# The last chunk of a two-layer attention kernel: its output work in one piece or in two halves

**Trace summary.** The page is one execution under the profiler, slowest core; times in us unless marked ns, Lnnn a source line. Parts: engine busy times, 40 slices in busy tenths (PEclk is TensorE's granted clock), DMA queues, the critical chain, the costliest instruction groups (busy, mean ns, idle before and its releaser), DMA issues.

```text
span 668.9 us, 23714 instructions
## 1 busy us (share of the span) xinstructions
PE 605.7 (91%) x9754; PEld 439.3 (66%) x9754; DVE 471.1 (70%) x1253; ACT 328.2 (49%) x655; POOL 209.6 (31%) x323
## 2 busy tenths in 40 slices
PE   4625989999999899999999999999999999999995
PEld 2413767776767577667676676677767776777774
DVE  5833868878788868778777686767576767676752
ACT  4512768868687867554453323432343234323360
POOL 6411535545455534233332102211221122112010
PEclk9957889989899989999999999999999999999997
DMA  7997797997988977777566574557456745574311
GB/s 178 234 189 165 169 235 184 243 240 192 242 213 210 241 181 210 188 181 194 165 172 170 139 189 128 122 154 189 133 134 149 202 122 140 145 182 131 61 36 32
DMA packets 152055, 113.45 MB, mean 170 GB/s; under 512 B 26060, under 2 KB 142732, under 8 KB 148876
## 3 DMA queue, kind: packets, MB, share of 16 engines
q1 hardware_dynamic: 151540, 111.89, 65.9%
q10 hardware_dynamic: 408, 0.05, 0.1%
HBM read 64.05 MB, written 46.14 MB: 165 GB/s over the span
## 4 chain that ended last, share of the span: by engine, by line
PE 64%; SPq 12%; DMA 10%; issue 5%; DVE 3%; ACT 3%; POOL 3%; DVEq 0%; ACTq 0%; POOLq 0%
PE ps_s L1085 15%; PE ps_av L1119 8%; PE ps_s L1105 6%; SPq L330 5%; DMA q_parts_dram<-qpart 5%; PE ps_a L1024 5%; PE ps_a L1025 4%; DMA qst<-q_parts_dram 4%; SPq L366 3%; PE ps_a L1053 3%; PE ps_a L1068 3%; PE ps_a L1020 3%; PE ps_a L1047 2%; PE ps_a L1014 2%; PE ps_a L1054 2%
## 5 line engine op out<-in xcount | busy, mean ns | idle before, releaser
L638 ACT ACTIVATE prob<-ps_s 128x512 f32<-128x512 f32 x256 | 144.2, 598 | 116.3 <-PE ps_s L1105 115.1
L783 DVE TENSOR_REDUCE mx<-ps_s 128x8 f32<-128x512 f32 x256 | 164.8, 686 | 34.6 <-PE ps_s L1085 32.2
L1085 PE MATMUL ps_s<-kbd,qst 96*64 96x128 bf16 x2048 | 142.4, 293 | 31.1 <-DMA qst<-q_parts_dram 23.6
L1085 PEld LDWEIGHTS ps_s<-kbd,qst 96*64 96x64 bf16 x2048 | 104.6, 125 | 72.6 <-issue 36.6
L1105 PEld LDWEIGHTS ps_s<-qst,kbd 102*128 102x128 bf16 x2048 | 85.8, 118 | 33.6 <-issue 28.9
L1105 PE MATMUL ps_s<-qst,kbd 102*128 102x64 bf16 x2048 | 92.1, 199 | 1.0 <-issue 0.4
L458 POOL CAST qpart<-q_rest 128x512 bf16<-128x512 f32 x32 | 19.6, 611 | 225.5 <-DVE q_rest L761 225.5
L1119 PE MATMUL ps_av<-prob,vbd 128*18 128x64 f32 x4096 | 82.2, 222 | 8.2 <-ACT prob L638 8.1
L1119 PEld LDWEIGHTS ps_av<-prob,vbd 128*18 128x18 f32 x4096 | 60.4, 98 | 43.0 <-ACT prob L638 20.1
L813 DVE TENSOR_TENSOR att<-ps_av,rden 64x128 f32<-64x128 f32 x256 | 73.9, 289 | 4.8
L645 ACT COPY av_sb<-ps_av 128x512 f32<-128x512 f32 x64 | 37.6, 587 | 63.3 <-PE ps_av L1119 62.9
(11 more groups left out here) (125 smaller groups left out, 911.7 us busy)
## 6 DMA issues: line engine op xcount, KB each, us to landing
kbd<-k_parts_dram SPq DMA_DIRECT2D x64, 384.0 KB, 5.9
qst<-q_parts_dram SPq DMA_DIRECT2D x192, 128.0 KB, 3.4
k_parts_dram<-kpart SPq DMA_DIRECT2D x32, 384.0 KB, 3.0
q_parts_dram<-qpart SPq DMA_DIRECT2D x32, 384.0 KB, 3.4
k_parts_dram<-kpart SPq DMA_DIRECT2D x32, 256.0 KB, 3.2
x<-in_x_dram SPq DMA_DIRECT2D x16, 256.0 KB, 4.5
ctx_sb<-in_ctx_dram SPq DMA_DIRECT2D x16, 256.0 KB, 5.0
k_parts_dram<-kpart SPq DMA_DIRECT2D x32, 128.0 KB, 4.1
```

What stands on the lines that cost most here:

```text
L638: nc.scalar.activation(prob[n % 4].rearrange("p h t -> p (h t)"), s2[n % 2][:], ACT.Exp).then_inc(exp_ok, 1)
L783: nc.vector.tensor_reduce(mx[:, 2 * g:2 * g + 2, :].rearrange("q b (g p) -> q g b p", p=NP)[:, :, :, p], s1[unit % 2][:].rearrange("q (g b ...
L1085: last = nc.tensor.matmul(s1[unit % 2][S * a:S * a + S, 128 * j:128 * j + 128], qst[c.r][0:ROWS, h, p, :], kbd[c.r][0:ROWS, h, :, p], star ...
```

**Old kernel.**

| what | value |
|---|---|
| time, median of 3 runs | 669.19 us (669.18 to 669.6) |
| the profiled execution's own time | 670.67 us |
| its span | 668.9 us |
| TensorE matmul busy | 605.7 us, 91% |
| VectorE busy | 471.1 us, 70% |
| ScalarE busy | 328.2 us, 49% |
| chain that ended last | PE 64%, SPq 12%, DMA 10%, issue 5%, DVE 3%, ACT 3%, POOL 3% |
| `av_sb<-ps_av 128x512` copy on ScalarE (L645) | 587 ns, mean of 64 |
| `mxT<-ps_s 96x256` copy on ScalarE (L623), the last one | 0.37 us |
| `out_dram<-ctx_sb` store of 256 KB (L358), issue to landing in the last 29 us | 2.3 us median |

**Reference program.**

```python
x = x + xattn(layernorm(x), ctx, ctx, Wq, Wk, Wv)          # layer 0, relu on q, k, v
h = layernorm(x)
gates, top_idx = softmax/top_k of relu(h.mean(1) @ gw1.T + gb1) @ gw2.T + gb2
def _svd_moe(x, Wm, U, S, V, b, idx, gates):
    main = jnp.einsum('bsd,od->bso', x, Wm)
    xv = jnp.einsum('bsd,bkrd->bksr', x, V[idx])
    xvs = xv * S[idx][:, :, None, :]
    eo = jnp.einsum('bksr,bkor->bkso', xvs, U[idx])
    return main + jnp.einsum('bkso,bk->bso', eo, gates) + b
q, k, v = (_svd_moe(h, ...) for each)
attn = softmax(einsum('bhsd,bhtd->bhst', q * SCALE, k))
x = x + _svd_moe(einsum('bhst,bhtd->bhsd', attn, v), oWm, oU, oS, oV, ob, top_idx, gates)
```

**Change tried.** The last chunk's turn, copy, ranks, scales, outputs, sum and store go in two halves of two pairs. The first half's turn stands ahead of the last two units of products with the values, and its ranks behind them; in the last step the second couple's turn of the products then comes ahead of the outputs of the chunk before, and the first half's outputs behind those. The second half stands behind the loop. The halves have banks of their own (`pa[0]`, `s1[0]`), and the turned result, the scaled ranks and the residual lie in buffers that are no longer used (`cT[0]`, `xvs["v"]`, `xn[1]`). The residual of the last chunk no longer waits for the result of the chunk before. The output goes out in two stores.

```diff
--- before.py
+++ after.py
@@ -205,6 +205,8 @@
         xv_ok = {p: sem("xv_ok_" + p) for p in "qkvo"}
         aT_ps, aT_ok, o_ps, o_ok, xo_ok = sem("aT_ps"), sem("aT_ok"), sem("o_ps"), sem("o_ok"), sem("xo_ok")
         g_pe, g_act, g_dve = sem("g_pe"), sem("g_act"), sem("g_dve")
+        e_aT, e_aT_ok, e_xv, e_xv_ok, e_o, e_xo, e_out = (
+            sem("e_aT"), sem("e_aT_ok"), sem("e_xv"), sem("e_xv_ok"), sem("e_o"), sem("e_xo"), sem("e_out"))
 
         block = st.enter_context(nc.Block())
 
@@ -237,6 +239,11 @@
 
         STEPS = [Step(g) for g in range(2 * NC)]
         LAST = Chunk(2 * NC - 1)
+        last_bank = (pa[0], s1[0])
+        last_attT, last_xv, last_xo = cT[0], xvs["v"], xn[1]
+
+        def half_cols(couple):
+            return slice(256 * couple, 256 * couple + 256)
 
         @block.sync
         def _(sp):
@@ -412,9 +419,12 @@
                     store_z(s.done)
                 if of(s.done, 1):
                     store(s.done)
-            store(LAST)
+            for couple in range(2):
+                sp.wait_ge(e_out, couple + 1)
+                pairs = slice(2 * couple, 2 * couple + 2)
+                sp.dma_start(o_d[:, LAST.c * NP:LAST.c * NP + NP, :][:, pairs], osb[LAST.k][:, pairs, :]).then_inc(d_out[LAST.k], 16)
             for k in range(2):
-                sp.wait_ge(d_out[k], 16 * NC // 2)
+                sp.wait_ge(d_out[k], 16 * NC // 2 + (16 if k == LAST.k else 0))
 
         @block.gpsimd
         def _(pool):
@@ -528,7 +538,10 @@
                     ahead_rstd(s.stat)
                 if of(s.att, 0):
                     residual(s.att, 1)
-            base(LAST)
+            pool.wait_ge(q_ps, 2 * NC)
+            pool.wait_ge(k_ps, 2 * NC)
+            nc.gpsimd.tensor_tensor(last_xo[:], x1[:, LAST.c * NP:LAST.c * NP + NP, :],
+                                    ob_bc[:, None, :].broadcast_to([128, NP, D]), ALU.add).then_inc(e_xo, 1)
 
         @block.scalar
         def _(act):
@@ -615,6 +628,10 @@
                         vbd[c.k][S * b:S * b + S, :, :, VW * b:VW * b + DH].rearrange("t p h d -> t (p h) d"),
                         pa[0][S * b:S * b + S, :].rearrange("t (p d) -> t p d", d=DH), ACT.Relu)
                 last.then_inc(v_ok, 1)
+
+            def last_turned(couple):
+                act.wait_ge(e_aT, couple + 1)
+                nc.scalar.copy(last_attT[:, half_cols(couple)], last_bank[couple][:, half_cols(couple)]).then_inc(e_aT_ok, 1)
 
             def maxT(c):
                 act.wait_ge(mT_pe, c.n + 1)
@@ -703,10 +720,12 @@
                 exps(a, 6, 7)
                 if of(d, 0):
                     z_turned(d)
+                if a.n == LAST.n:
+                    last_turned(0)
                 products(a, 1)
                 if of(v, 0):
                     values(v)
-            att_turned(LAST)
+            last_turned(1)
 
         @block.vector
         def _(dve):
@@ -836,6 +855,22 @@
                     dve.wait_ge(d_out[c.k], (c.u - NC // 2) * 16)
                 nc.vector.tensor_tensor(osb[c.k][:].rearrange("t p f -> t (p f)"), pa[1][:],
                                         xo[:].rearrange("t p f -> t (p f)"), ALU.add).then_inc(o_ok, 1)
+
+            def last_rank(couple):
+                dve.wait_ge(e_xv, couple + 1)
+                first = LAST.c * 2 * NP + NP * couple
+                nc.vector.tensor_tensor(last_xv[:, half_cols(couple)].rearrange("e (b t) -> e b t", t=S),
+                                        last_bank[couple][:, half_cols(couple)].rearrange("e (b t) -> e b t", t=S),
+                                        sg["o"][:, first:first + NP].rearrange("e (b o) -> e b o", o=1).broadcast_to([128, NP, S]),
+                                        ALU.mult).then_inc(e_xv_ok, 1)
+
+            def last_result(couple):
+                dve.wait_ge(e_o, couple + 1)
+                dve.wait_ge(e_xo, 1)
+                dve.wait_ge(d_out[LAST.k], (NC // 2 - 1) * 16)
+                pairs = slice(2 * couple, 2 * couple + 2)
+                nc.vector.tensor_tensor(osb[LAST.k][:, pairs, :].rearrange("t p f -> t (p f)"), last_bank[couple][:, half_cols(couple)],
+                                        last_xo[:, pairs, :].rearrange("t p f -> t (p f)"), ALU.add).then_inc(e_out, 1)
 
             def gate_logits(run):
                 dve.wait_ge(g_pe, 2 + 3 * run)
@@ -937,11 +972,18 @@
                 if m is not None:
                     maxima(m, 4)
                     maxima(m, 5)
-                if of(d, 1):
+                if a.n == LAST.n:
+                    last_rank(0)
+                    divide(a, 1)
                     result(d)
-                divide(a, 1)
-            gate_rank(LAST, "o", pa[1])
-            result(LAST)
+                    last_result(0)
+                elif of(d, 1):
+                    result(d)
+                    divide(a, 1)
+                else:
+                    divide(a, 1)
+            last_rank(1)
+            last_result(1)
 
         @block.tensor
         def _(pe):
@@ -1041,6 +1083,28 @@
                 for p in range(NP):
                     last = nc.tensor.transpose(pa[1][:, 128 * p:128 * p + 128], att[c.k][:, p, :], ident[:])
                 last.then_inc(aT_ps, 1)
+
+            def last_turn(couple):
+                pe.wait_ge(att_ok, LAST.n * 2 + (couple + 1))
+                if couple == 0:
+                    pe.wait_ge(v_ok, 2 * NC)
+                    pe.wait_ge(mT_ok, 2 * NC)
+                for p in range(2 * couple, 2 * couple + 2):
+                    last = nc.tensor.transpose(last_bank[couple][:, 128 * p:128 * p + 128], att[LAST.k][:, p, :], ident[:])
+                last.then_inc(e_aT, 1)
+
+            def last_ranks(couple):
+                pe.wait_ge(e_aT_ok, couple + 1)
+                nc.tensor.matmul(last_bank[couple][:, half_cols(couple)], W("oV"), last_attT[:, half_cols(couple)],
+                                 start=True, stop=True).then_inc(e_xv, 1)
+
+            def last_output(couple):
+                pe.wait_ge(e_xv_ok, couple + 1)
+                for p in range(2 * couple, 2 * couple + 2):
+                    cols = slice(128 * p, 128 * p + 128)
+                    nc.tensor.matmul(last_bank[couple][:, cols], last_attT[:, cols], W("oW"), start=True, stop=False)
+                    last = nc.tensor.matmul(last_bank[couple][:, cols], last_xv[:, cols], W("oU"), start=False, stop=True)
+                last.then_inc(e_o, 1)
 
             def output_ranks(c):
                 pe.wait_ge(aT_ok, c.c + 1)
@@ -1237,19 +1301,27 @@
                     values(v, p)
                 if of(d, 0):
                     turn_z(d, p)
+                if a.n == LAST.n:
+                    last_turn(0)
                 times_values(a, 6)
                 times_values(a, 7)
                 if m is not None:
                     scores(m, 4)
                     scores(m, 5)
+                if a.n == LAST.n:
+                    last_ranks(0)
+                    turn(a, 1)
+                    output(d)
+                    last_output(0)
+                    continue
                 if of(d, 1):
                     output(d)
                 if s.gate is not None:
                     pe.wait_ge(g_dve, 1 + 15 * s.gate)
                 turn(a, 1)
-            turn_att(LAST, None)
-            output_ranks(LAST)
-            output(LAST)
+            last_turn(1)
+            last_ranks(1)
+            last_output(1)
 
 
 _P = ("Wm", "U", "S", "V", "b")
```

**Forecast.** One chain across engines bounds the end: TensorE free at 657.75, plus 3.6 us for the second half, plus a store of at most 2.76, ends at 664.1, 4.8 less; predicted 664.7 us, range 663.8 to 666.0.

**Effect.** The kernel now needs 0.62% less time.

The changed kernel takes 665.58 us in the median of 16 runs, the kernel before 669.18 us in 16 runs beside them. The medians differ by 3.6 us, the means (669.48 and 665.36) by 4.1. The ratio over the single runs is 0.9938, with a 95% interval of 0.9915 to 0.9962: faster by 0.4 to 0.9%, or 2.5 to 5.7 us. Single runs scatter (662.31 to 667.57 and 664.89 to 674.56), so the traces have to say where the time went. The profiled execution took 666.58 us with a span of 664.9 us; TensorE's matmuls are busy for 604.3 us (91%).

A forecast was written before the change was run, and what follows sets the result against it.

The forecast's parts named there:

- a bare chain bounds the end: In the tail where the change acts, only one chain across engines is left; TensorE's share of the span says little.
- The feared way to no gain: In the tail, half-sized pieces cost nearly what whole ones do, all at low clock; time stays at 669.2 us.
- TensorE, and no longer the division, would hold the second half's turn: Division over near 656.55 us; TensorE busy with turn 0.45, older outputs 2.02, half the last outputs 1.0, until 657.75.
- the second half needs 3.6 us from turn to sum at full clock: Second half: turn 0.4, copy 0.4, ranks 0.56, scales 0.4, outputs 1.2, sum 0.4, waits about 0.05 between; ends 661.35.
- the store takes at most 2.76 us: After the last sum, the store takes at most 2.76 us and ends at 664.1.
- the clock stays up for most of the tail: TensorE works nearly without a gap until 657.75, so full clock was favoured for most of the tail.
- the two cases: Whole kernel from the median of 669.19: 664.4 us at full clock; 665.6 if the clock falls again, 1.15 us more.

**Why the prediction was right.**

The forecast was 664.7 us (663.8 to 666.0); 665.58 us was measured, against 669.18 for the kernel before (ratio over the single runs 0.9938, 0.9915 to 0.9962). In the traces, the stretch that the change touches, from the start of the ranks of the chunk before the last to the end, fell from 17.72 to 12.56 us. The kernels between split that, all in us. The last turn is that of the last chunk's attention result, or of its second half; the last sum adds the residual, and the store follows it.

| kernel | until the last turn | turn to last sum | to the end | all |
|---|---|---|---|---|
| before | 6.41 | 8.55 | 2.76 | 17.72 |
| before, TensorE's waits filled with unused matmuls | 6.41 | 6.02 | 2.80 | 15.23 |
| before, new order alone, chunk whole | 6.17 | 5.99 | 2.77 | 14.93 |
| halves, old order | 7.34 | 3.72 | 2.37 | 13.43 |
| full change with one store | 6.52 | 3.68 | 2.79 | 12.99 |
| full change | 6.52 | 3.68 | 2.36 | 12.56 |

**The main cause.** The last chunk's lone chain across three engines became short in two ways of about equal weight. TensorE kept its 2.4 GHz level in it: 2.5 us, shown by the kernel before with only its waits filled (8.55 to 6.02). And a half goes through it in place of the whole: 2.3 us (6.02 to 3.68). The weights hold in this order, clock first: an estimate from the same rows is that a half at the low clock would lose only half of the 2.5 us, so with the halves counted first they would have about 3.6 and the clock 1.3. The new order alone and the halves alone each kept the clock up. The smaller last store gives 0.4 us (2.79 to 2.36); the turn that ends the first column comes 0.1 us later.

**That a bare chain bounds the end, not TensorE's work.** Right. All the gain lies behind the last turn; until that turn the changed kernel takes 0.1 us longer. The feared way to no gain, that half-sized pieces cost nearly what whole ones do, didn't come: at the same clock 3.68 us against 6.02.

**That TensorE, and no longer the division, would hold the second half's turn, near 6.57 us into the stretch** (657.75 in the time of the trace before). Right: 6.52. The division is over 0.9 us ahead of the turn, which waits for outputs on TensorE. That the sum came out so near was luck: two sizes inside missed by 0.3 us each, in opposite directions. The first half's turn put off the end of the products by 0.5 us (from 2.15 to 2.68), not 0.25. The turn, the older outputs and the first half's then took 3.18 us, not 3.47.

**That the second half needs 3.6 us from turn to sum at full clock.** Right: 3.68. Its ranks were taken as exactly half of 1.12 and took 0.71, more than half; the waits between were shorter than the 0.05 us assumed for each.

**That the store takes at most 2.76 us.** It took 2.36. The bound was right, and the sum lay 0.4 us high for it.

**That the clock stays up for most of the tail.** Right, but on too narrow a reason. The argument was that TensorE would now work nearly without a gap up to the second half. In the kernel before TensorE waited 1.84 us ahead of the last chunk's turn and 0.68 us ahead of its ranks, and in four traces of four the clock fell in that second wait or at its end. With the long wait filled, down to 0.55 us, it stayed up (17.72 to 15.25 us in the stretch). It also stayed up with the long wait in place and only the short waits behind it partly filled (1.84 and 0.24 us up to the ranks; 15.18 us in the stretch). With halves in the old order it stayed up too, with a wait of 0.95 us ahead of the turn and 0.46 us ahead of the ranks. No single wait explains it. What the kernels that kept the clock share is less idle time of TensorE in these two waits together: 0.5 to 2.1 us where the kernel before has 2.5. That this is the cause is argued from one trace of each and not shown, and what exactly decides stays open. The Trainium skill ("TensorE: Matmul & The Clock Gate", section "Part 1: The HAM clock gate") says that the gate goes by how busy the array has recently been, with the low level as its default. The traces here agree: the same ranks took 2.09 us without and 1.14 us with extra matmuls ahead of them.

**That the two cases would be 664.4 us at full clock and 665.6 at the low one.** The measured median, 665.58, is the figure of the low clock, though the clock stayed up. The stretch tells them apart: the sum gives it 12.9 us at full clock and 14.1 at the low one, and it took 12.56. So the timed median bears out the size of the gain, and only the trace bears out the clock.

**What the timing can't show.** The medians differ by 3.6 us, and the stretch is 5.2 us shorter. Both lie in the interval of 2.5 to 5.7 us. Whether the rest is scatter ahead of the tail (its start moves over 7.6 us in eleven traces) or something the change costs upstream isn't settled; nothing in the traces points to the second. The longer executions mostly have a lower granted clock over the whole span (0.969 in the shortest of the changed kernel's, 662.31 us, and 0.956 in the longest, 667.57).

**What to carry to other kernels.**

The last item of a pipeline has nobody to hide it: read its chain alone, from the last shared work to the end, and cut it in pieces of which all but the last fit beside work that is still running. Look at the granted clock in that chain first; where waits there bring it down, filling them (with real work of another half, or even with matmuls nobody reads) gave back 2.5 us of 17.7 here. And when the gain is smaller than the scatter of whole runs, compare traces from a point where the same work begins.

**What the runs showed of the hardware.**

- Extra matmuls made the kernel faster: 1280 unused columns in the waits of the tail took the stretch from 17.7 to 15.2 us, and 512 columns behind the last chunk's turn did as much (15.18 us). The clock fell ahead of the outputs where it fell, so of these 512 it must be the 256 ahead of the ranks that kept it from falling there (argued, from one trace). It hadn't been expected that so little, placed behind the long wait, would do.
- The clock also rises late. In the four traces of the kernel before it fell 0.05 to 0.67 us behind the end of the last chunk's turn, ahead of or at the start of the ranks, and stayed at the 1.2 GHz level until the last outputs, through the 2.1 us of the ranks and nearly all of the outputs' 3.7 (in one trace all of them).
- The last store's time hangs little on its size: 2.79 us for 256 KB and 2.36 for 128 KB in the changed kernel, measured from the last sum to the end of the span. The Trainium skill ("DMA: Bandwidth & Descriptors", section "Anatomy of one DMA — SWDGE (gpsimd) path") describes a DMA as a fixed cost and a part that goes with the bytes. By the rate it gives, an estimate for another issuing path than this store's, 128 KB would be 0.30 us; measured are 0.43.
